# Moments of image 0 taken in the head, far rows stored first and the rest added in memory

**Trace summary.** The page is one execution under the profiler, slowest core; times in us unless marked ns, Lnnn a source line. Parts: engine busy times, 40 slices in busy tenths (PEclk is TensorE's granted clock), DMA queues, the critical chain, the costliest instruction groups (busy, mean ns, idle before and its releaser), DMA issues.

```text
span 1864.9 us, 26764 instructions
## 1 busy us (share of the span) xinstructions
PE 1759.5 (94%) x9712; PEld 1403.5 (75%) x9712; DVE 1463.2 (78%) x2139; ACT 1069.0 (57%) x1833; POOL 204.1 (11%) x94
## 2 busy tenths in 40 slices
PE   2887899999999999999999999999999999998998
PEld 1766788788878888788887888878887888886554
DVE  5564378886888878788788878888787877888797
ACT  0454577656785578656775567755686545553221
POOL 2000011101101101110111011011011101111111
PEclk9988999999999999999999999999999999999999
DMA  7443234443553344444354335433443432332242
GB/s 281 133 145 105 91 132 183 175 149 120 198 204 125 116 180 177 155 142 180 123 198 175 125 144 198 187 125 133 163 181 145 142 136 77 141 119 96 99 157 100
DMA packets 58736, 277.51 MB, mean 149 GB/s; under 512 B 6640, under 2 KB 9968, under 8 KB 42224
## 3 DMA queue, kind: packets, MB, share of 16 engines
q1 hardware_dynamic: 57024, 274.75, 40.3%
q10 hardware_dynamic: 1584, 1.05, 0.2%
HBM read 207.62 MB, written 67.11 MB: 147 GB/s over the span
## 4 chain that ended last, share of the span: by engine, by line
PE 79%; DVE 11%; ACT 5%; issue 4%; DMA 1%; SPq 0%; DVEq 0%; ACTq 0%; POOL 0%; POOLq 0%
PE conv_ps L515 12%; PE conv_ps L516 11%; PE conv_ps L517 11%; PE wide_ps L577 10%; PE gram_ps L616 10%; PE wide_ps L586 5%; PE wide_ps L593 5%; PE conv_ps L563 5%; PE gram_ps L647 4%; PE gram_ps L645 2%; DVE win_lo L1083 2%; DVE e_block L940 1%; PE gram_ps L652 1%; DVE points L1069 1%; ACT e_block L740 1%
## 5 line engine op out<-in xcount | busy, mean ns | idle before, releaser
L515 PE MATMUL conv_ps<-win_hi,wc_hi 128*128 128x512 f32 x1056 | 477.0, 452 | 0.0
L516 PE MATMUL conv_ps<-win_lo,wc_hi 128*128 128x512 f32 x1056 | 423.6, 401 | 0.0
L517 PE MATMUL conv_ps<-win_hi,wc_lo 128*128 128x512 f32 x1056 | 423.0, 401 | 0.0
L757 ACT ACTIVATE xt<-wide_ps 128x512 f32<-128x512 f32 x256 | 152.0, 594 | 381.4 <-PE wide_ps L586 380.4
L1195 POOL TENSOR_TENSOR diffs<-x_tile 128x1024 f32<-128x1024 f32 x64 | 185.9, 2905 | 1354.1 <-ACT near_sb L794 1354.0
L616 PE MATMUL gram_ps<-xt,et 128*128 128x129 f32 x2048 | 256.7, 277 | 23.8 <-ACT et L760 22.6
L616 PEld LDWEIGHTS gram_ps<-xt,et 128*128 128x128 f32 x2048 | 250.6, 192 | 37.3 <-ACT xt L757 21.5
L788 ACT ACTIVATE win_hi<-points 128x1024 fp32r<-128x1024 f32 x176 | 187.3, 1064 | 127.5 <-DVE points L1059 48.2
L577 PE MATMUL wide_ps<-x_ring,wk_now 128*128 128x512 f32 x512 | 246.1, 604 | 1.3 <-DVE wk_now L931 1.3
L515 PEld LDWEIGHTS conv_ps<-win_hi,wc_hi 128*128 128x128 f32 x1056 | 201.4, 191 | 54.9 <-issue 19.0
L516 PEld LDWEIGHTS conv_ps<-win_lo,wc_hi 128*128 128x128 f32 x1056 | 201.9, 191 | 52.8 <-issue 18.9
(11 more groups left out here) (156 smaller groups left out, 2323.5 us busy)
## 6 DMA issues: line engine op xcount, KB each, us to landing
x_ring<-in_x SPq DMA_DIRECT2D x128, 512.0 KB, 5.9
out<-stage SPq DMA_DIRECT2D x64, 1024.0 KB, 4.8
x_pair<-in_x SPq DMA_DIRECT2D x114, 512.0 KB, 4.3
x_tile<-in_x SPq DMA_DIRECT2D x48, 1152.0 KB, 5.0
x_tile<-in_x SPq DMA_DIRECT2D x16, 1088.0 KB, 4.8
points<-in_x SPq DMA_DIRECT2D x6, 512.0 KB, 10.8
x_tile<-in_x SPq DMA_DIRECT2D x4, 512.0 KB, 12.7
x_tile<-zeros SPq DMA_DIRECT2D x16, 64.0 KB, 4.8
```

Of the source, the lines that this page charges most:

```text
L515: pe.matmul(ps_out, w_hi, m_hi, start=start, stop=False)
L516: pe.matmul(ps_out, w_hi, m_lo, start=False, stop=False)
L517: return pe.matmul(ps_out, w_lo, m_hi, start=False, stop=stop)
```

**Old kernel.**

| | before |
|---|---|
| time, median of 3 runs (lowest to highest) | 1868.15 us (1863.36 to 1868.24) |
| profiled execution: time, span | 1866.69 us, 1864.9 us |
| TensorE busy, whole span | 1759.5 us, 94% |
| TensorE busy, 300 to 1640 us | 1319.3 us of 1340 |
| TensorE busy, 50 to 165 us | 94.1 us of 115 |
| VectorE, ScalarE, GpSimd busy | 1463.2, 1069.0, 204.1 us |
| HBM read, written | 207.62 MB, 67.11 MB |
| a store of 1 MB, issue to landing | 4.8 us |
| last tile: two split units begin, two native units begin | 1846.62 us, 1851.28 us |
| last sum of the last tile ends | 1860.58 us |

**Task.**

```python
# x: (8, 128, 128, 128), images x channels x height x width
xn = gn(x)                                  # 32 groups, eps 1e-5
q, k, v = split(einsum("bchw,oc->bohw", xn, w_qkv))     # 4 heads of 32
k = softmax(k, axis=pixels)
context = einsum("bhdn,bhen->bhde", k, v)   # 32 x 32 per head
out = einsum("bhde,bhdn->bhen", context, q)
x1 = x + einsum("bchw,oc->bohw", out, w_out) + b_out
y = x1 + conv3x3(gn(x1), weight)            # padding 1
```

**Patch.**

- The second moments of blocks 0 to 10 of image 0 are taken in the head, in float32, as one sum in a bank of their own (`head_turn`, `head_moments`, and moves by ScalarE); blocks 11 to 15 follow one by one, in float32 too. The first group statistics come after this on TensorE. Three late loads of the head also wait for the transposes.
- Image 0 has an order of events of its own, with the Gram product one block behind.
- Statistics of images 2 to 7: even blocks by ScalarE as before, odd ones by VectorE (`bn_stats`); their totals are closed one block later, as are the group mean and variance. Image 1's stay with VectorE.
- The rows that the far units give are stored for a whole tile at once (rows 2 and 3 are scaled copies made by ScalarE); VectorE's two sums per tile go, and near, origin and edge rows are added in memory by an accumulating store from GpSimd's queue.
- In the last image units 4 and 5 are split too; only 0 and 1 stay native.

```diff
+HEAD_BLOCKS = 11
+FIRST_GROUPS = (tuple(range(HEAD_BLOCKS)),) + tuple((b,) for b in range(HEAD_BLOCKS, BLOCKS))
...
-NATIVE_UNITS = (0, 1, 4, 5)
+NATIVE_UNITS = (0, 1)
...
-        out += [] if first else [("sum_low", t - 1)]
...
-        out += [] if first else [("sum_high", t - 1)]
+        out += [] if first else [("send", t - 1)]
...
-        out += [("take_near", t)]
+        out += [("take_near", t), ("far_rows", t)]
...
+def first_step_events():
+
+    out = [("load_tile", 0), ("load_tile", 1)]
+    pending = iter(range(BLOCKS))
+    for b in range(BLOCKS):
+        out += [("key", b + 1), ("turn", b, 0), ("max", b + 1), ("evict", b, 0), ("exp", b + 1)]
+        out += [("gram", b - 1), ("add_gram", b - 1)] if b else [("add_cov", 0, 0)]
+        out += [("turn", b, 1), ("evict", b, 1)]
+        out += moment_events(0, b) if b else []
+        out += {12: [("mean", 1), ("deviation", 1)], 13: [("variance", 1), ("eps", 1)], 14: [("scale_key", 1)]}.get(b, [])
+        out += [("prepare", b - 1)] if 1 <= b < 6 else []
+        out.append(("load", b + RING))
+        for _ in range(0 if b > 11 else 2 if b % 3 == 2 else 1):
+            j = next(pending)
+            out += [("stat", 1, j), ("load_stat", j + 2)]
+        out += [("moments", 1)] if b == 11 else []
+        out += FIRST_TILE.get(b, [])
+    return out + [("gram", BLOCKS - 1), ("add_gram", BLOCKS - 1), ("fold", 0, 0)]
...
-            out += {12: [("mean", q + 1), ("deviation", q + 1)], 13: [("variance", q + 1), ("eps", q + 1)]}.get(b, [])
+            out += {13: [("mean", q + 1), ("deviation", q + 1)], 14: [("variance", q + 1), ("eps", q + 1)]}.get(b, [])
...
-            out += [("moments", q + 1)] if b == 11 else []
+            out += [("moments", q + 1)] if b == 12 else []
...
                 if n > 12:
 
                     sp.wait_ge(first_stats, n - 8)
+                    sp.wait_ge(head_turned, 2 * (n - 8))
...
+                    elif what == "far_rows":
+                        sp.wait_ge(far_rows_made, at[0] + 1)
+                        sp.dma_start(rows_of(out, at[0]), far_sum.rearrange("c t r w -> c (t r w)")).then_inc(far_stored, 16)
...
+            def head_turn(n):
+
+                pe.wait_ge(*first_signal(n))
+                for h in range(2):
+
+                    if n:
+                        pe.wait_ge(head_moved, 2 * (n - 1) + h + 1)
+                    for i in range(SUB):
+                        last = pe.transpose(head_banks[h][:, i * 128:(i + 1) * 128],
+                                            first_place(n)[:, h * HALF + i * 128:h * HALF + (i + 1) * 128], ident[:, :])
+                    last.then_inc(head_turned, 1)
+
+            def head_moments(n):
+                pe.wait_ge(head_moved, 2 * n + 2)
+                for i in range(2 * SUB):
+                    last = pe.matmul(head_cov_ps, xt[:, n % 2, i, 1:GRAM], xt[:, n % 2, i, 1:GRAM],
+                                     start=(n == 0 and i == 0), stop=(n == HEAD_BLOCKS - 1 and i == 2 * SUB - 1))
+                last.then_inc(cov_done if n == HEAD_BLOCKS - 1 else head_summed, 1)
+
             pe.wait_ge(weights_loaded, 16 * 8)
+            for n in range(HEAD_BLOCKS):
+                head_turn(n)
+                if n:
+                    head_moments(n - 1)
+            head_moments(HEAD_BLOCKS - 1)
...
+                    elif what == "far_rows":
+                        act.wait_ge(far_summed, at[0] + 1)
+                        act.activation(far_sum[:, :, 2:4], far_sum[:, :, 0:2], ACT.Identity, scale=P2).then_inc(far_rows_made, 1)
...
-                        if at[0] == 1:
+                        if at[0] == 1 or at[1] % 2:
                             statistics(*at)
...
+                    elif what == "send":
+                        t = at[0]
+                        pool.wait_ge(origin_added, t + 1)
+                        pool.wait_ge(edge_added, t + 1)
+                        pool.wait_ge(far_stored, 16 * (t + 1))
+                        pool.dma_start(rows_of(out, t), stage[:, t % 2].rearrange("c t r w -> c (t r w)"),
+                                       accum_op=ALU.add).then_inc(stage_added[t % 2], 16)
```

More of the change, by code:

```diff
@@ L53, with groups_of, groups_until, moments_native @@
 MOMENT_GROUPS = ((0,), (1,), (2,), (3,)) + tuple((b, b + 1) for b in range(4, BLOCKS, 2))
-GROUP_COUNT = len(MOMENT_GROUPS)
 NATIVE_BLOCKS = 4
+HEAD_BLOCKS = 11
+FIRST_GROUPS = (tuple(range(HEAD_BLOCKS)),) + tuple((b,) for b in range(HEAD_BLOCKS, BLOCKS))
+def groups_of(q):
+    return MOMENT_GROUPS if q else FIRST_GROUPS
+def groups_until(q):
+    return sum(len(groups_of(i)) for i in range(q))
+def moments_native(q, b):
+    return q == 0 or b < NATIVE_BLOCKS
 LAST_TILE = ALL_TILES - TILES
-NATIVE_UNITS = (0, 1, 4, 5)
+NATIVE_UNITS = (0, 1)
 def native_pair(t, pair):
@@ L97, in unit_events @@
         out += [("origin", t)]
-        out += [("row_end", t), ("edge", t), ("sum_low", t), ("sum_high", t)] if last else []
+        out += [("row_end", t), ("edge", t), ("send", t)] if last else []
         out += [("low", t + 1, 1), ("ends", t + 1), ("load_tile", t + 3)] if ahead else []
@@ L112, in moment_events @@
         q, b = q - 1, BLOCKS
-    return [(what, q, n) for n, group in enumerate(MOMENT_GROUPS) if q >= 0 and group[-1] == b - 1
-            for what in ("cov", "add_cov")]
+    if q < 0 or (q == 0 and b == HEAD_BLOCKS):
+        return []
+    return [(what, q, n) for n, group in enumerate(groups_of(q)) if group[-1] == b - 1 for what in ("cov", "add_cov")]
 def compose_events(p, units):
@@ L170, in step_events @@
         out += moment_events(q, b)
-        out += [("second", p)] if b == 0 and p >= 0 else []
+        out += [("second", p)] if b == 0 else []
         if composes:
@@ L176, in step_events @@
             chain(3 * b + 1)
-        out += [("max", s + 1)] if q and s + 1 < ALL_BLOCKS else []
+        out += [("max", s + 1)] if s + 1 < ALL_BLOCKS else []
         out += [("scale_key", q + 1)] if q + 1 < IMAGES and b == 14 else []
@@ L183, in step_events @@
         out += [("gram", s)]
-        out += [("exp", s + 1)] if q and s + 1 < ALL_BLOCKS else []
-        out += [("split", s)] if b >= NATIVE_BLOCKS else []
+        out += [("exp", s + 1)] if s + 1 < ALL_BLOCKS else []
+        out += [] if moments_native(q, b) else [("split", s)]
         out += [("root", p)] if chained and b == LAG - 1 else []
@@ L193, in step_events @@
         if q + 1 < IMAGES:
-            out += [("pivot", q + 1)] if b == 0 and q else []
+            out += [("pivot", q + 1)] if b == 0 else []
             for _ in range(0 if b > 11 else 2 if b % 3 == 2 else 1):
@@ L319, in build @@
         tile_loaded = [sem(f"tile_loaded{n}") for n in range(2)]
-        stage_free = [sem(f"stage_free{n}") for n in range(2)]
+        head_turned = sem("head_turned")
+        head_moved = sem("head_moved")
+        head_summed = sem("head_summed")
         weights_step = sem("weights_step")
@@ L325, in build @@
         stat_summed = sem("stat_summed")
-        stat_done = sem("stat_done")
+        stat_done = [sem(f"stat_done{n}") for n in range(2)]
         totals_ready = sem("totals_ready")
@@ L381, in build @@
         edge_added = sem("edge_added")
-        out_made = sem("out_made")
+        far_rows_made = sem("far_rows_made")
+        far_stored = sem("far_stored")
+        stage_added = [sem(f"stage_added{n}") for n in range(2)]
         CONSTANTS = 10
@@ L402, in splits, with rows_of @@
             q, b = divmod(s, BLOCKS)
-            return (BLOCKS - NATIVE_BLOCKS) * q + b - NATIVE_BLOCKS + 1
+            return (BLOCKS - NATIVE_BLOCKS) * (q - 1) + b - NATIVE_BLOCKS + 1
         def moments_before(q, b):
-            return GROUP_COUNT * q + sum(1 for group in MOMENT_GROUPS if group[-1] < b)
+            return groups_until(q) + sum(1 for group in groups_of(q) if group[-1] < max(b, HEAD_BLOCKS if q == 0 else 0))
+        def rows_of(image, t):
+            p, r = divmod(t, TILES)
+            return image[p, :, r * TILE_ROWS * WIDTH:(r + 1) * TILE_ROWS * WIDTH]
         def windows_split(t, pair):
@@ L412, in windows_split @@
                 return PAIRS * t + pair + 1
-            return PAIRS * LAST_TILE + t - LAST_TILE + 1
+            split = [n for n in range(PAIRS) if not native_pair(t, n)]
+            return PAIRS * LAST_TILE + len(split) * (t - LAST_TILE) + split.index(pair) + 1
         def weights_made(p, u):
@@ L607, in gram_product @@
                     pe.wait_ge(tap_sums_ready, q)
-                if q + 1 < IMAGES and b == 12:
+                if q + 1 < IMAGES and b == (13 if q else 12):
                     pe.wait_ge(dev_ready, q + 2)
-                if q + 1 < IMAGES and b == 13:
-                    pe.wait_ge(var_eps_ready, q + 2)
+                if q == 0 and b == 13:
+                    pe.wait_ge(var_eps_ready, 2)
                 for h in range(2):
@@ L620, in moment_product @@
             def moment_product(q, n):
```

(38 more changed lines are left out.)

102 lines of the change are left out of this document (54 added, 48 removed).

**Predicted.** TensorE was taken to bound the steady images, over 98% busy. Image 0 with head -22, statistics waits -11, last image -6 and the end +3 summed to -36 us, so 1832 us, range 1814 to 1858.

**Effect.** The edit saved 2.4% of the run time.

The changed kernel took 1819.87 us, median of four runs (1817.95 to 1822.13), against 1865.76 us for the kernel before in the same series (1862.55 to 1868.24). The ratio is 0.9755, 95% interval 0.9732 to 0.9779. The forecast was 1832 us (1814 to 1858). The profiled executions, 1866.69 and 1818.53 us, lie 48.2 us apart, as do their spans.

What follows compares the result with a forecast made beforehand.

Steps and rivals of the forecast that it cites:

- Head: Before image 0: eleven blocks of moments, 29 us plus some 4 at half clock, put the first key product 19 us later.
- Image 0: Image 0: blocks of 6.2 us for eleven, 7.5 for the rest; image 1's key near 151 us, gaining 22 us, head included.
- Waits for statistics: Later images: TensorE's six waits, 13.4 us, should nearly go with sums closed earlier and ScalarE doing half; 11 us gained.
- Last image: Last image: two more units per tile split and VectorE two sums lighter, gaining 6 us over eight tiles.
- other reason for the tiles: Last image's tiles: two more units split, 4.65 us per pair against the native 5.31; part of the 6 us gain.
- the end: End of the kernel: 2.4 us of sums traded for a slower accumulating store, costing plus 3 us.
- The way to the other side: GpSimd's accumulating stores outlast nine free units, holding TensorE some 1 us per tile or more; near 1900 us; slower 0.11.

**Why the prediction was right, and where its sum was not.**

Of the gain of 45.9 us, 19.3 belong to image 0 and 13.9 to the new store, each undone alone, and 10.7 to the statistics of images 2 to 7 taken by ScalarE and VectorE in turn, undone under the old store. The main cause is the order of work in image 0, with the Gram product of a block taken one block later: it took away the 21 us in which TensorE waited for ScalarE to evict the transposes of e. Undoing that order alone, and leaving the moments in the head, cost 34.1 us (1853.96 against 1819.87 us), more than all that image 0 gained, as a head longer by 18.8 us then shortens the blocks by 6.1 us only; keeping the order with a head of one block in place of eleven cost nothing that can be measured (1820.82 us). With image 0 wholly as before the kernel took 1839.16 us. One rival is open: the second moments of blocks 4 to 15 of image 0, which were split before, became float32 together with the order, and no run has the old order with float32 moments in their blocks, so how the 19.3 us divide between the two is not shown.

Head: forecast 19 us later, first key product at 52 us. It came at 52.6, and its parts held: the last small weight landed at about 16.4 us, a block took 2.66 us. The forecast added 4 us, as TensorE would start at the half clock. The transposes of the first two blocks did take 3.63 us in place of 1.74, but the granted clock of that stretch is shown as 1.00, so that it was the clock rests on the pace alone. Behind the 3.37 us gap before the first key product it is in the clock too: the first key products took 3.78 us each, at 0.50, against 1.88 later, at 1.00.

Image 0: forecast 22 us, key product of image 1 near 151 us. It came at 151.76 us, and the closing chain of the image (small products that turn its sums into the weights of the convolution) opened 20.3 us sooner. That the forecast met this so well is in part luck. It had blocks of 6.2 us for eleven and 7.5 for the rest; from the first key product to image 1's there are 16 blocks, so this makes 105.7 us, and from 52 us the key would come at 157.7, not 151: one block is missing from the sum. The blocks were shorter than forecast, 5.7 us for eleven and 7.2 for five, and this made up for the slip. The forecast did not see either that the head and the moments in the blocks trade almost evenly: 19.7 us later at the start, some 1.8 us shorter for each of ten blocks; with a head of one block image 1's key product came 2.8 us sooner still (149.01 us).

Waits for statistics: forecast 11 us, as the sums would close one block before they are used and ScalarE would have half of them. The six waits fell from 13.4 to 9.6 us only. The sums closed one block before their use in the kernel before too: closing and use both moved one block later. What went is VectorE's wait for ScalarE's last statistics block, 12.8 us in these six places before and nothing after: the closing now stands a block behind the last statistics, and ScalarE has half of them; which of the two did it is not shown. But VectorE comes to its closing steps late, from other work without a gap, and they take 1.9 us in place of 0.7, as it closes two kinds of sums; TensorE waits for that instead. Yet images 1 to 7 became 14.5 us shorter, as other waits went too (TensorE idle for 29.7 us before, 20.6 after), and as TensorE kept the upper of its clocks (2.4 and 1.2 GHz) for more of the time: 9.1 us less idle and 5.4 us less busy for the same 8499 instructions. Most of it belongs to the statistics in turn and their later closing: with the old store, old statistics gave 1515.2 us for these images and new ones 1503.0.

Last image: forecast 6 us for eight tiles, less the 3 of a slower last store. The last stretch became 13.4 us shorter. ScalarE copies the product of a far unit (one of the six units of a tile) once per tile, and these copies cut the stretch in three. Left out by the forecast was the first part, the closing chain of the last image, where TensorE has only units to fill in: from its opening to the first copy it took 43.0 us before (1698.7 to 1741.7) and 34.0 after (1663.9 to 1697.9), 9.0 less; the same 136 instructions took 39.4 us at a mean clock of 0.89 and take 31.2 at 1.00. The seven distances between the eight copies became 4.4 us shorter (103.0 to 98.6; the last one 14.82 before, 14.07 after), near the forecast. From the last copy to the end it is 20.25 us both times: the accumulating store ends 8.8 us after the last edge row is made, where it was 6.8 us before with two sums in between, but that row comes sooner. It is VectorE, rid of two sums of 1.22 us per tile, that answers sooner: with the old store, and so with the sums back on it, the first copy came 41.5 us after the chain opened (1666.6 to 1708.1), and the last stretch took 165.5 us, about the 166.2 of before. The forecast's other reason for the tiles, that two more units are split, did not carry: with the units split and the sums back a tile took 15.24 us, more than before. (It had also set the distance between starts of a split pair, 4.65 us, against the shown time of a native one, 5.31.)

So the sum of -36 us came out as -46 in the medians and -48 in the profiles; the term that was mis-sized is the end, forecast at 3 us and measured at 13.4. The runs add up to the same: with the old store and the old statistics the kernel was at 1844.44 us, 21.2 below the kernel before (1865.64 in that series); the new statistics took 10.7 us off that (1833.75), and the new store 13.9 more.

The way to the other side was forecast as accumulating stores that outlast their buffer. That did not come: such a store lands in 11.8 us, 13.4 at most, and neither a product of TensorE nor a sum of VectorE waits for one. But the stores were near to doing harm in another way, which the forecast had not seen. With all statistics of images 2 to 7 on ScalarE, as before, the kernel took 1895.51 us, 30 us more than the old kernel: the loads for the statistics came 7.5 us after their issue where without these stores they come after 4.9, ScalarE stood before them for 93 us, and its evictions with it. With the old store as well it took 1844.44 us. The statistics in turn are worth 75.6 us under the new store and 10.7 under the old one; the store is worth 13.9 us with the new statistics and costs 51.1 with the old. Neither may be judged alone. Whether the accumulation or only the added bytes make the loads late is not shown.

The Trainium skill, "DMA: Bandwidth & Descriptors", in "Queues, rings and completion order", says that a DMA engine takes turns between the queues that have work; the late loads beside a store from another queue, 7.5 us against 4.9, agree with that. The Trainium skill, on the same page in "Anatomy of one DMA — SWDGE (gpsimd) path", fits a transfer from GpSimd's queue as about 2.0 us plus its bytes at 436 GB/s, which for 1 MB is an estimate of 4.4 us; the accumulating store's 11.8 us does not agree, nor do the 7.6 us of the last one, issued when the other stores had landed, and the measurement decides.

**What to carry to other kernels.**

Where one engine waits each block for another's copy, first give it the neighbour block's product to do in that time: here undoing that alone cost 34.1 us, and without it, work moved out of the blocks made things worse: image 0's blocks became 6.1 us shorter in all, for a head that was 18.8 us longer. Count the blocks of a forecast again before adding them up: here one was missing, and only faster blocks hid it. A part that measures as a loss alone may pay beside another: undo parts one by one from the full change, and undo two that share an engine or a queue together as well. Look at the drain of a kernel as a stage of its own: here, with little left to overlap, VectorE, no bottleneck elsewhere, set the pace there, and TensorE's granted clock fell with it (0.89 before, 1.00 after).

**What the hardware showed that was not expected.**

An accumulating store of 1 MB from GpSimd's queue took 11.8 us to land (median of 64), a plain one 4.5, and GpSimd some 0.9 us to issue. The last one, with no other store beside it, still took 7.6 us. The profile's HBM count rose by 67.11 MB written and by nothing read (207.62 MB both times), though each such store adds to what lies in memory.

Before the change, a wait of TensorE of 2.14 us (at 776.85 us) was followed by products mostly at the lower clock (granted clock 0.55), 1.34 us for three in place of 0.79; such a wait costs more than its length. Its length alone does not decide it: one of 1.04 us in image 0 was followed by a clock of 0.58, one of 2.10 us by 1.00.
